# A new order of the prologue, and the second quad's tables made at the end of the first step

### What does this kernel compute?

```python
def _get_kernel(log_dt, C, log_A_real, A_imag, length):
    dt = jnp.exp(log_dt)
    A = -jnp.exp(log_A_real) + 1j * A_imag
    dtA = A * dt[:, None]
    P = dtA[:, :, None] * jnp.arange(length, dtype=jnp.float32)
    Cs = Cc * (jnp.exp(dtA) - 1.0) / A
    return 2.0 * jnp.einsum('hn,hnl->hl', Cs, jnp.exp(P)).real
...
mask = (jnp.arange(Lq) < length[:, None]).astype(u.dtype)
u_m = u * mask[:, None, :]
y = causal_convolution_by_fft(u_m, kernel)[..., :Lq]
y = y + u_m * D[:, None]
x = x + y * mask[:, None, :]      # x: 128 sequences, 128 channels, 2048 places
```

### Which lines change?

The prologue is put into a new order. The four groups of channel 0's input are transposed at once into four banks; ScalarE makes their high parts, and VectorE makes their low parts straight from the banks after the first matrices' low part has been asked for, where GpSimd made them before from a copy. The matrices of a channel wait for the split of the readout's real part alone. GpSimd begins the powers and the readout of channel 1 when that split of channel 0 is there. The input of channel 1 is transposed and split in the prologue, and the projections of channel 0 are multiplied there, where step -1 did both before. The mask is made in step -1. The tables of quad 1 (six reductions, four magnitude operations) stood at four places of VectorE's step -1 and now stand in one block before its last output.

```diff
 
             eng.wait_ge(par_ready, PAR_DTA)
             arguments(0)
-            for t, (is_matrices, g) in enumerate(PROLOGUE_GROUPS):
-                if not is_matrices:
-                    hi, lo = (U[0][i][:, 4 * g:4 * g + 4, :].rearrange("p j b -> p (j b)") for i in range(2))
-                    eng.wait_ge(hi_done, t + 1)
-                    eng.wait_ge(first_turned, t + 1)
-                    eng.tensor_tensor(lo, UF[:, t % 2, :], hi.bitcast(F32), ALU.subtract).then_inc(splits, 1)
-            eng.wait_ge(powers_ready, 2)
+            eng.wait_ge(k_split, 1)
             for i in range(2):
                 outer(eng, prod, i, X, 1, AA - 1).then_inc(gen_step, 1)
             powers_sum(1, 1)
...
+                            eng.wait_ge(q_split, k + 2)
...
-            for t, (is_matrices, i) in enumerate(PROLOGUE_GROUPS):
-                if is_matrices:
-                    if i == 0:
-                        angle_magnitude(0)
-                        sines(0)
-                        sines(1)
-                        cosines(0, 0)
-                        cosines(0, 1)
-                    q_hi_of(i, i)
-                    split_hi(t, ps_mat, TPK[:, i, 0, CH:])
-                else:
-                    split_hi(t, ps_split[t % 2], u_hi(i, 0))
-                    eng.activation(UF[:, t % 2, :], ps_split[t % 2][:, :], ACT.Copy).then_inc(first_turned, 1)
+            for g in range(4):
+                eng.wait_ge(first_turned, g + 1)
+                eng.activation(u_hi(g, 0), first_banks[g][:, :], ACT.Copy).then_inc(first_hi, 1)
+            angle_magnitude(0)
+            sines(0)
+            sines(1)
+            cosines(0, 0)
+            cosines(0, 1)
+            q_hi_of(0, 0)
+            split_hi(MATRICES_0, ps_mat, TPK[:, 0, 0, CH:])
+            for g in range(2):
+                split_hi(INPUTS_1 + g, ps_split[g], u_hi(g, 1))
+            q_hi_of(1, 1)
+            for g in range(2, 4):
+                split_hi(INPUTS_1 + g, ps_split[g % 2], u_hi(g, 1))
+            split_hi(MATRICES_1, ps_mat, TPK[:, 1, 0, CH:])
...
             def k_lo_of(h, r):
+                eng.wait_ge(k_hi, h + 1)
+                eng.tensor_tensor(QK[N:P, r % 2, :], Qf[0:N, r % 2, 0:CH], QK[0:N, r % 2, :].bitcast(F32),
+                                  ALU.subtract).then_inc(k_split, 1)
+
+            def q_lo_of(h, r):
+
                 eng.wait_ge(q_hi, h + 1)
-                eng.tensor_tensor(QK[N:P, r % 2, :], Qf[0:N, r % 2, 0:CH], Q[0:N, r, 0, 0:CH].bitcast(F32), ALU.subtract)
-
-            def q_lo_of(r):
-
                 eng.tensor_tensor(Q[:, r, 1, 0:NQ], Qf[:, r % 2, 0:NQ], Q[:, r, 0, 0:NQ].bitcast(F32),
                                   ALU.subtract).then_inc(q_split, 1)
...
-            for t, (is_matrices, i) in enumerate(PROLOGUE_GROUPS):
-                if is_matrices:
-                    k_lo_of(i, i)
-                    q_lo_of(i)
-                    if i == 0:
-                        decay_scalars(slice(0, UNROLL))
-                        eng.wait_ge(splits, t + SPLIT_CREDIT)
-                    split_lo(t, ps_mat, TPK[:, i, 1, CH:], TPK[:, i, 0, CH:])
-            first_mask()
+            def first_lo(g):
+                hi, lo = (U[0][i][:, 4 * g:4 * g + 4, :].rearrange("p j b -> p (j b)") for i in range(2))
+                eng.wait_ge(first_hi, g + 1)
+                eng.tensor_tensor(lo, first_banks[g][:, :], hi.bitcast(F32), ALU.subtract).then_inc(first_split, 1)
+
+            k_lo_of(0, 0)
+            first_lo(0)
+            first_lo(1)
+            split_lo(MATRICES_0, ps_mat, TPK[:, 0, 1, CH:], TPK[:, 0, 0, CH:])
+            first_lo(2)
+            first_lo(3)
+            q_lo_of(0, 0)
+            decay_scalars(slice(0, UNROLL))
+            for g in range(2):
+                u_lo(INPUTS_1 + g, g, 1)
+            k_lo_of(1, 1)
+            q_lo_of(1, 1)
+            for g in range(2, 4):
+                u_lo(INPUTS_1 + g, g, 1)
+            split_lo(MATRICES_1, ps_mat, TPK[:, 1, 1, CH:], TPK[:, 1, 0, CH:])
...
                     if exists(k, 3):
@@ -1019,11 +1031,10 @@
                         if 7 <= s <= 10:
                             magnitudes(q + 2, s - 7)
                     elif first(k):
-                        if d < 2:
-                            for i in range(3):
-                                reduction(1, 3 * d + i)
-                        else:
-                            for part in (0, 1) if d == 2 else (2, 3):
+                        if d == 3:
+                            for i in range(6):
+                                reduction(1, i)
+                            for part in range(4):
                                 magnitudes(1, part)
 
                 next_decays(slice(0, UNROLL - 1))
@@ -1033,6 +1044,8 @@
                 new_scale(1)
                 input_lo(0)
                 input_lo(1)
+                if first(k):
+                    first_mask()
                 output(0)
...
             def matrices_group(h, r, t, free):
 
-                eng.wait_ge(q_split, h + 1)
+                eng.wait_ge(k_split, h + 1)
...
+            def turn_inputs(bank, g, r):
+                for j in range(4):
+                    J = 4 * g + j
+                    ins = eng.transpose(bank[:, P * j:P * (j + 1)], x_all[:, r, P * J:P * (J + 1)], ident[:, :])
+                return ins
+
             def input_group(g, r, free):
                 eng.wait_ge(splits, free)
-                for j in range(4):
-                    J = 4 * g + j
-                    ins = eng.transpose(ps_split[g % 2][:, P * j:P * (j + 1)], x_all[:, r, P * J:P * (J + 1)], ident[:, :])
-                ins.then_inc(transposed, 1)
+                turn_inputs(ps_split[g % 2], g, r).then_inc(transposed, 1)
...
-            for t, (is_matrices, i) in enumerate(PROLOGUE_GROUPS):
-                if is_matrices:
-                    if i == 0:
-                        eng.wait_ge(dve_params, 7)
-                        for j in range(2, 4):
-                            parameters(j)
-                    matrices_group(i, i, t, t + SPLIT_CREDIT if i > 0 else None)
-                else:
-                    input_group(i, 0, t + 1)
+            for g in range(4):
+                turn_inputs(first_banks[g], g, 0).then_inc(first_turned, 1)
+            eng.wait_ge(dve_params, 7)
+            for j in range(2, 4):
+                parameters(j)
+            matrices_group(0, 0, MATRICES_0, None)
+            eng.wait_ge(x_loaded[1], 16)
+            eng.wait_ge(first_split, 2)
+            for g in range(2):
+                turn_inputs(ps_split[g], g, 1).then_inc(transposed, 1)
+            eng.wait_ge(first_split, 4)
+            eng.wait_ge(splits, MATRICES_0 + (SPLIT_CREDIT + 1))
+            projection(ps_new[0], 0, 0, 4).then_inc(new_projected, 1)
+            projection(ps_old, 0, 4, 3).then_inc(old_projected, 1)
+            for g in range(2, 4):
+                input_group(g, 1, INPUTS_1 + g + (SPLIT_CREDIT - 1))
+            matrices_group(1, 1, MATRICES_1, MATRICES_0 + (SPLIT_CREDIT + 1))
...
-                        eng.wait_ge(splits, (PRO_GROUPS if first(k) else group_no(k - 1, 3) + 1) + SPLIT_CREDIT)
+                        if not first(k):
+                            eng.wait_ge(splits, group_no(k - 1, 3) + (SPLIT_CREDIT + 1))
                         eng.wait_ge(t_loaded[new_r], 32 if first(k) else (quad + (u == 3)) * 32 + 32)
                     dst = ps_y[d % 2][:, CH:2 * CH]
                     first_block(dst, new_r, d, first(k))
                     ins = second_block(dst, new_r, d)
                     if d == 0 and first(k):
                         ins.then_inc(y_ready, 1)
-                        projection(ps_new[0], 0, 0, 4).then_inc(new_projected, 1)
...
+                    if d == 1:
+                        eng.wait_ge(q_split, k + 2)
                     eng.wait_ge(new_split, new_state_no(k, d - 1) + 1)
...
                 def inputs(g):
-                    if exists(k, 2):
+                    if exists(k, 2) and not first(k):
```

More of the change, by code:

```diff
@@ L74, in build @@
         U = [[sb(f"u{r}{p}", [P, NB, P], F32R) for p in ("hi", "lo")] for r in range(UNROLL)]
-        UF = sb("u_f32", [P, 2, 512])
         SF = sb("state_f32", [P, HANDOFFS, P])
@@ L171, in build @@
         dve_gen_step = sem("dve_gen_step")
+        k_hi = sem("k_hi")
+        k_split = sem("k_split")
         q_hi = sem("q_hi")
@@ L176, in build @@
         first_turned = sem("first_turned")
+        first_hi = sem("first_hi")
+        first_split = sem("first_split")
         splits = sem("splits")
@@ L208, in exists @@
             return not isinstance(k, int) or k + lead < H
-        PROLOGUE_GROUPS = ((False, 0), (False, 1), (False, 2), (False, 3), (True, 0), (True, 1))
-        assert len(PROLOGUE_GROUPS) == PRO_GROUPS
+        MATRICES_0, INPUTS_1, MATRICES_1 = 0, 1, 5
+        first_banks = (ps_split[0], ps_split[1], ps_y[1], ps_new[1])
         def y_no(k, d):
```

(26 more changed lines are left out.)

### What does the profiler show before the change?

The page is one execution under the profiler, slowest core; times in us unless marked ns, Lnnn a source line. Parts: engine busy times, 40 slices in busy tenths (PEclk is TensorE's granted clock), DMA queues, the critical chain, the costliest instruction groups (busy, mean ns, idle before and its releaser), DMA issues.

```text
span 1653.1 us, 47828 instructions
## 1 busy us (share of the span) xinstructions
PE 1612.1 (98%) x12804; PEld 1571.3 (95%) x12804; DVE 1288.3 (78%) x3349; ACT 1350.1 (82%) x3605; POOL 1383.8 (84%) x2955
## 2 busy tenths in 40 slices
PE   2899999999999999999999999999999999999998
PEld 2899999999999999999999999999999999999998
DVE  7777787777888777878877877877878777877875
ACT  3788878888888888888888888888888888888886
POOL 4788888888888888888888889888888888888884
PEclk9999999999999999999999999999999999999999
DMA  3355555556555555555555555555555555555554
GB/s 95 92 191 192 195 176 199 189 190 200 182 197 187 193 199 180 199 195 179 199 195 184 196 187 196 184 196 198 175 200 191 188 199 185 195 190 192 197 183 159
DMA packets 81186, 306.60 MB, mean 185 GB/s; under 512 B 10897, under 2 KB 48402, under 8 KB 48530
## 3 DMA queue, kind: packets, MB, share of 16 engines
q1 hardware_dynamic: 81170, 306.42, 53.9%
HBM read 167.90 MB, written 138.48 MB: 185 GB/s over the span
## 4 chain that ended last, share of the span: by engine, by line
PE 86%; DMA 4%; DVE 4%; issue 3%; ACT 1%; POOL 1%; SPq 0%; POOLq 0%; DVEq 0%; ACTq 0%
PE ps_y L1064 54%; PE ps_split L1091 12%; PE ps_new L1064 10%; PE ps_old L1064 7%; DMA x<-in_x 2%; PE ps_mat L1083 2%; DMA out<-x 1%; PE ps_mat L1084 1%; ACT state_rotated L649 1%; DVE u1lo L878 0%; POOL prod L273 0%; DVE x L989 0%; DVE toeplitz_proj_k L878 0%; POOL state_f L486 0%; ACT state L687 0%
## 5 line engine op out<-in xcount | busy, mean ns | idle before, releaser
L649 ACT ACTIVATE state_rotated<-state_f,lam 64x128 f32<-64x128 f32 x1536 | 617.7, 402 | 40.3
L989 DVE COPY_PREDICATED x<-mask,ps_y 128x512 f32<-128x512 uint8 x508 | 374.3, 737 | 232.3 <-issue 232.1
L1064 PE MATMUL ps_y<-readout,state 128*128 128x256 f32 x2688 | 417.1, 286 | 4.8 <-POOL state L499 4.8
L1064 PEld LDWEIGHTS ps_y<-readout,state 128*128 128x128 f32 x2688 | 370.4, 189 | 15.8 <-POOL state L499 5.7
L273 POOL TENSOR_TENSOR prod<-tab 128x256 f32<-128x256 f32 x508 | 324.7, 645 | 7.7 <-DVE tab L258 3.4
L1091 PE MATMUL ps_split<-ident,x 128*128 128x128 f32 x2048 | 296.0, 278 | 7.0 <-POOL u0lo L447 3.6
L486 POOL TENSOR_TENSOR state_f<-state_scaled,state_rotated 128x128 f32<-128x128 f32 x384 | 178.8, 466 | 123.8 <-DVE state_scaled L961 86.2
L493 POOL TENSOR_TENSOR state_f<-state_scaled,state_rotated 128x128 f32<-128x128 f32 x384 | 189.3, 493 | 102.1 <-ACT state_rotated L649 94.3
L505 POOL TENSOR_TENSOR state<-state_f,state 128x128 fp32r<-128x128 f32 x512 | 238.0, 465 | 7.3 <-ACT state L687 7.3
L1091 PEld LDWEIGHTS ps_split<-ident,x 128*128 128x128 f32 x2048 | 224.4, 142 | 9.9 <-POOL u0lo L447 4.4
L1064 PE MATMUL ps_y<-toeplitz_proj_k,u0hi 128*128 128x256 f32 (+1 forms) x1024 | 187.5, 275 | 1.6 <-DMA toeplitz_proj_k<-k_pad 1.6
(11 more groups left out here) (171 smaller groups left out, 3824.2 us busy)
## 6 DMA issues: line engine op xcount, KB each, us to landing
x<-in_x SPq DMA_DIRECT2D x128, 1024.0 KB, 5.4
out<-x SPq DMA_DIRECT2D x127, 1024.0 KB, 4.6
toeplitz_proj_k<-k_pad SPq DMA_DIRECT2D x256, 128.0 KB, 4.5
k_pad<-toeplitz_proj_k SPq DMA_DIRECT2D x128, 32.0 KB, 2.0
out<-x SPq DMA_DIRECT2D x1, 640.0 KB, 5.8
out<-x SPq DMA_DIRECT2D x3, 128.0 KB, 2.1
c_in<-in_L_cond_C SPq DMA_DIRECT2D x1, 64.0 KB
k_pad<-zero SPq DMA_DIRECT2D x1, 64.0 KB, 11.8
```

Of the source, the lines that this page charges most:

```text
L649: eng.activation(Zr[half, p, :], SF[other, src, :], ACT.Copy, scale=lam[other, r, 1:2]).then_inc(rotated, 1)
L989: ins = eng.copy_predicated(both_, mask[:, d, :, :], bank[:, :].rearrange("p (h n) -> p h n", h=2))
L1064: ins = eng.matmul(dst, lhs[i == 2], rhs[i == 1], start=first and i == 0, stop=i == 2, skip_group_check=True)
```

### What were the times without the change?

| what | before |
|---|---|
| median of three runs | 1650.79 us |
| profiled execution: its time, its span | 1654.84 us, 1653.1 us |
| TensorE matmul busy | 1612.1 us (98%) |
| VectorE, ScalarE, GpSimd busy | 1288.3, 1350.1, 1383.8 us |
| TensorE busy from 0 to 70 us | 35.8 us |
| TensorE busy from 110 to 160 us | 50.0 us |
| TensorE waits from 110 to 1600 us | 0.8 us |

### What did the forecast say?

TensorE's restart at step 0's state product was taken as the bound: first state 6.6 us sooner (36.3 us), plus 11 us to staging and 7.3 us to restart, gives 54.6 us, 6.3 us sooner: 1644.5 us, range 1641.5 to 1648.5.

### What happened to the run time?

New time over old: 0.9946, so faster.

The changed kernel takes 1641.71 us (median of six runs, 1639.41 to 1643.75) against 1650.59 us before (six runs, 1649.87 to 1651.5): a ratio of 0.9946, 95% interval 0.9933 to 0.9958, so 8.9 us less. Timed once more beside the kernel before, it took 1644.32 against 1652.85 us, 8.5 us less.

What follows compares the result with a forecast made beforehand.

Steps and rivals of the forecast that it cites:

- The path: From about 61 us TensorE hardly waits; its restart at 60.91 us follows GpSimd's staging, a VectorE chain and the first state.
- some 4 us of the 5.1: Prologue: two pairs of VectorE products run without GpSimd's subtractions beside them, saving some 4 us of 5.1.
- The late start of GpSimd on channel 1: Prologue: GpSimd starts channel 1's powers later, so VectorE's outer products, sums and readout run without a rival, 1.8 us more.
- The fear that the late start would hold up the first state: Rival: late start and long list before matrices 1 hold first state near 41 us; 1651 us; within 0.2% 0.11.
- The step that failed: Prologue: matrices 0 come 6 us sooner, and after a changed list the first state at about 36.3 us, 6.6 us sooner.
- the count: Step -1: 11 us from first state to staging, against 10.7 before, then an unchanged 7.3 us to TensorE's restart.
- The block of tables: Step -1: ten table operations, about 3.2 us, stand in a row; ScalarE's sines (2.1 us) wait and end the block.

### Why was the prediction right, and its sum too small?

Forecast were 1644.5 us, 6.3 us below the kernel before; measured were 1641.71 us, 8.9 us below. That lies only 0.2 us inside the lower end of the forecast range (1641.5 us). The path was right; that the range held was partly luck. In what follows, matrices 0 are the first channel's matrices, the first state is the first one that VectorE copies out, and staging is GpSimd's making of the second quad's tables of powers, behind which TensorE's unbroken run begins.

**The main cause: GpSimd's subtractions left VectorE's way.** In the prologue before, two pairs of VectorE's 128x128 products took 2.51 and 2.61 us, because GpSimd was subtracting channel 0's low parts at the same time; in the changed kernel they take 0.49 and 0.50 us. With GpSimd given such subtractions again, into a tile that nothing reads and with all else as changed, the kernel took 1649.6 us, 3.55 us below the kernel before on its chip, where the changed kernel was 8.9 and 8.5 us below in its own two comparisons; step 0's matrices came 3.87 us later. So some 4 to 5 us of the gain is this one overlap. The prediction said that some 4 us of the 5.1 would go: right.

It fits the Trainium skill, "SBUF — State Buffer", section "Who interferes with whom": a VectorE instruction with two inputs in SBUF contends with a GpSimd instruction that reads SBUF. The section "SBUF: two separate sides" of the same page adds that whichever starts first holds the shared ports for its whole instruction and the other waits. The trace agrees: with GpSimd's subtractions beside it, a product of 0.28 us took 1.24 and 1.34 us, and four subtractions took 5.14 us.

**The late start of GpSimd on channel 1: right, and worth 2 us at the first matrices.** The prediction put 1.8 us on VectorE's outer products, sums and readout running alone. With GpSimd started early again, the first matrices came 2.00 us later, step 0's matrices 1.14 us later, and the kernel took 1646.01 us, 7.1 us below the kernel before, against 8.5 and 8.9 us for the changed kernel. These gains were measured on different chips and their intervals overlap, so the trace carries this. The fear that the late start would hold up the first state did not come true: channel 1's readout was ready at 28.5 us, and VectorE, busy with channel 0's and channel 1's low parts, took it up at 29.54 us.

**The step that failed: the first state was put 6.6 us sooner, and it came 8.2 us sooner.** In three more executions with the new prologue it came 8.8 to 9.4 us sooner. Two terms were missing or too small; both are read from the two traces and were not tried by a run of their own. The first matrices now wait for the split of the readout's real part alone: they start 6.96 us sooner on TensorE (23.81 against 30.77 us), although the readout itself came only about 6.1 us sooner (finished at 22.85 against 28.93 us), so 0.9 us more than the sum had. And the list between the first matrices and the first state shrank more than forecast: from the start of the low part of matrices 0 to the first state it was 10.49 us before and 9.33 us after (8.22 to 8.88 us in the three more executions). In those 10.49 us lay the Toeplitz matrix's trip to DRAM and back, from 33.19 us until TensorE's next product at 38.61 us; the changed kernel multiplies channel 0's projections in that time, and the trip leaves the path.

**From the first state on the count held.** Forecast were 11 us to staging and 7.3 us from there to TensorE's restart, the state product of step 0; they were 11.35 us and 7.29 us. So the state product came 7.57 us sooner, against 6.3 us forecast, and step 0's matrices 7.96 us sooner. The remaining 0.9 us to the 8.9 us measured is within the ratio's interval; it isn't traced to anything.

**The block of tables gives part of the gain back.** The prediction saw that ScalarE's sines would wait for the last reduction and end the block. In the changed kernel the last reduction starts at 43.54 us, the sines end at 45.92 us, and GpSimd begins staging at 46.05 us. With the tables spread as before, and the new prologue kept, it is 10.12 and 10.13 us from the first state to staging in two executions, against 11.34 and 11.35 us with the block: the block costs 1.2 us there, which the prediction's 11 us held without a price of its own. On one chip that kernel took 1641.58 us, the changed one 1644.32 us and the kernel before 1652.85 us, so that the new prologue alone gained 11.3 us and the block gave 2.7 us back; on another chip the new prologue alone gained 9.2 us. The part of the 2.7 us beyond 1.2 us is not traced to the block. In the old prologue the block cost nothing that can be measured (ratio 1.0002, interval 0.9993 to 1.0012): there VectorE's input splits, which stand between the magnitude operations, had already held the last of these back to 53.17 us, and staging moved by only 0.67 us.

### What carries over to other kernels?

When two vector engines share a prologue, compare the durations of the same form with and without the neighbour at work: a 0.28 us product that reads 1.24 us is waiting for the neighbour's instruction, and moving that work later paid at once here, since the bottleneck engine was waiting for this prologue. Work for another engine (here reductions that ScalarE's sines need) should be issued as early as its inputs allow; gathered into one block at the end, its consumer's time is added to the block's (1.2 us here). Before crediting a difference of two spans, check how far each profiled execution lies from its own kernel's median, and before crediting one of two moments, how far it moves between executions of one kernel: the first state moved by up to 1.18 us with the prologue unchanged.

### What did the runs show of the hardware that was not expected?

**An operand in PSUM keeps VectorE clear of GpSimd.** In the changed kernel VectorE splits channel 0 from PSUM while GpSimd works on channel 1; in the timeline:

```profile
23.78 1.29 DVE L939 TENSOR_TENSOR u0lo<-ps_split,u0hi 128x512 fp32r<-128x512 f32 x2
...
25.98 0.68 DVE L939 TENSOR_TENSOR u0lo<-ps_y,u0hi 128x512 fp32r<-128x512 f32 x1
...
23.83 1.20 POOL L275 TENSOR_TENSOR prod<-tab 128x256 f32<-128x256 f32 x2 [13.33 <-DVE readout_real L881]
...
25.91 1.25 POOL L275 TENSOR_TENSOR prod<-tab 128x272 f32<-128x272 f32 x2
```

Each subtraction took 0.68 to 0.69 us, and the same form took 0.69 us with GpSimd idle (the low part of matrices 0 in the kernel before, at 32.41 us). The section of the Trainium skill's page "SBUF — State Buffer" named above says this of a VectorE instruction with at most one SBUF input outside its two-port modes, and the trace agrees. It is why those subtractions could move to VectorE without a new collision.

**VectorE can wait through several GpSimd instructions in a row.** Right behind the state product of step 0 VectorE subtracts a readout's high part; in the changed kernel:

```profile
54.00 0.51 POOL L408 COPY tab<-tab_next 128x400 f32<-128x400 f32 x1
...
54.30 2.33 DVE L887 TENSOR_TENSOR readout<-readout_f,readout 128x257 fp32r<-128x257 f32 x1
...
54.48 0.46 POOL L489 TENSOR_TENSOR state_f<-state_scaled,state_rotated 128x128 f32<-128x128 f32 x1
...
54.89 0.46 POOL L501 TENSOR_TENSOR state<-state_f,state 128x128 fp32r<-128x128 f32 x1
...
55.31 0.62 POOL L275 TENSOR_TENSOR prod<-tab 128x256 f32<-128x256 f32 x1
```

GpSimd is busy without a gap from 54.00 to 56.95 us. This subtraction took 2.32 to 2.34 us in four of the eight profiled executions and 0.49 to 0.51 us in the other four, the kernel before among the first. TensorE's new wait of 0.90 us at 57.34 us ends with the VectorE instruction that stands behind it.

**TensorE's clock dropped at another place.** In windows of the kernel before (us, busy of PE, PEld, DVE, ACT and POOL, granted clock, DMA share, GB/s):

```profile
57.60:60.80 3.20, 0.06 (x1) 0.00 (x0) 0.67 (x2) 1.84 (x5) 3.20 (x8) 1.00 1.00 249
60.90:64.00 3.10, 3.09 (x14) 3.09 (x15) 3.08 (x3) 2.98 (x9) 3.10 (x8) 0.50 0.15 63
```

and of the changed kernel:

```profile
45.60:48.10 2.50, 1.59 (x12) 1.45 (x12) 1.40 (x6) 2.40 (x6) 1.97 (x6) 1.00 0.86 228
48.20:51.40 3.20, 3.20 (x10) 2.46 (x10) 1.36 (x4) 0.89 (x3) 3.20 (x8) 0.51 0.49 192
53.30:57.00 3.70, 3.10 (x25) 2.90 (x25) 3.67 (x5) 3.52 (x11) 3.70 (x9) 1.00 0.00 0
```

Before, the lower level (0.50, 1.2 GHz) fell on the state product of step 0, after 3.2 us of idling, and six of its matmuls took 1.65 us. After the change it fell earlier, on projections that TensorE finished before it had to wait anyway, and the six took 0.97 us. Most of what this gave went into the new wait of 0.90 us at 57.34 us: from the state product to step 0's matrices it was 7.32 us before and 6.93 us after. Nor is the place fixed by the kernel: in a second execution of the changed kernel the clock fell twice, at 47.5 to 50.4 us (0.50) and 53.9 to 57.2 us (0.51), and the stretch took 7.39 us; in one execution with the tables spread it read 1.00 from 44 to 66 us, VectorE's subtraction took 0.49 us, and the stretch took 5.76 us.

**Undisturbed steps are exact, disturbed ones are not.** Steps repeat at 12.43 to 12.50 us, but the sum above that from step 4 on was between 1.6 and 7.6 us in the profiled executions of the kernel before, the changed one and four variants of the two, partly waits for the input's load (2.2 us in all in the kernel before, one of 1.31 us at 108.12 us), partly steps at the head of the loop that took about 12.6 us. What sets the latter was not tried.
